# Scan stage of a graph and state-space layer chain: half-size state, another order of the slot, and two added products per slot

## The edit

The state is kept as 128 x 128: head 2j+k of pair j lies on partitions 64k to 64k+63 and columns 64j to 64j+63. With it the two state products of a slot write one half of the partitions each, the products of y with the state become four of 64 x 64 weights, the decay factor of the state becomes a vector per partition and pair, and ScalarE writes the turned rows in one copy of 320 columns in place of two. TensorE issues the group product right behind the turned rows, ahead of the output projection and the sums of squares. VectorE adds the state of chunk q late in slot q, where before it was the first work of slot q+1, and the taps, the gates and the SiLU are moved about. The gates `zs` get a buffer for each parity of the block. The doubled columns are asked for one slot earlier. And in each slot TensorE runs two products of `ident` with `upto` into the columns of y that the first real product (start=True) then overwrites; nobody reads them.

```diff
@@ -879,7 +879,8 @@
         upto = k.sb("upto", [P, P])
         dt = k.sb("dt", [P, NT, HM])
         cum = k.sb("cum", [P, NT * HM])
-        decay = k.sb("decay", [P, 2, NT, HM])
+        decay = k.sb("decay", [P, NT, HM])
+        whole = k.sb("whole", [P, NT, 2])
         crow = k.sb("crow", [P, CROW_RING, HM * P])
         erow = k.sb("erow", [P, EROW_RING, 2, P])
         HALO = TAPS - 1
@@ -890,7 +891,7 @@
         xs = k.sb("xs", [P, 2, 2, BLK])
         bc = k.sb("bc", [P, 2, BLK])
         cc = k.sb("cc", [P, 2, BLK])
-        hs = k.sb("hs", [P, 2, DI])
+        hs = k.sb("hs", [P, 2, 2 * PM])
         ps_r = k.ps("r", [P, 2, BLK])
         names = ("raw_ps raw_ready conv_done tanh_done xs_ready exp_done g_ps x_ps "
                  "gap_ready gm_ready mx_ready cd_ready xrow_ready xdt_ready xdec_ready y_ps st_ps hd_ready hs_ready "
@@ -1193,9 +1194,13 @@
                         act.dma_start(cum_d[v, :, :].rearrange("(s r) l -> r s l", s=2), cumt[:, v, :, :]
                                       ).then_inc((cum_out, exp_out)[v], 16)
                     act.wait_ge(sums_ps, 3)
-                    for i in range(2):
-                        nc.scalar.activation(decay[:, i, :, :], sums_at(1 + i)
-                                             .rearrange("p (t h) -> p t h", h=HM), ACT.Exp).then_inc(exps, 1)
+                    nc.scalar.activation(decay[:, :, :], sums_at(1).rearrange("p (t h) -> p t h", h=HM),
+                                         ACT.Exp).then_inc(exps, 1)
+                    for half in range(2):
+                        rows = slice(half * S, (half + 1) * S)
+                        nc.scalar.activation(whole[rows, :, :], sums_at(2)[rows, :]
+                                             .rearrange("p (t j k) -> p t j k", j=2, k=2)[:, :, :, half],
+                                             ACT.Exp).then_inc(exps, 1)
                     for g in range(1, G):
                         tanh(act, 0, g)
 
@@ -1335,12 +1340,12 @@
             gm = s.sb("gm", [P, 2, P])
             mx = s.sb("mx", [P, 2, HM, P])
             cd = s.sb("cd", [P, 2, 2, P])
-            xrow = s.sb("xrow", [P, 2, DI + 3 * S])
+            xrow = s.sb("xrow", [P, 2, DI + S])
             xdt = s.sb("xdt", [P, 2, DI])
             xdec = s.sb("xdec", [P, 2, DI])
-            hd = s.sb("hd", [P, DI])
+            hd = s.sb("hd", [P, 2 * PM])
             zt = s.sb("zt", [P, BLK])
-            zs = s.sb("zs", [P, 2, BLK])
+            zs = s.sb("zs", [P, 2, 2, BLK])
             y = s.sb("y", [P, 2, 2, BLK])
             sq = s.sb("sq", [P, 2, BLK])
 
@@ -1356,9 +1361,8 @@
             def heads(v):
                 return v.rearrange("p (h d) -> p h d", h=HM)
 
-            def b_places(q):
-
-                return xrow[:, q % 2, DI:].rearrange("p (k s) -> p k s", k=3)[:, 0::2, :]
+            def by_pair(v):
+                return v.rearrange("p (j d) -> p j d", j=2)
 
             def place(q):
 
@@ -1384,7 +1388,7 @@
                     for i in range(2, NT):
                         load_gaps(sp, i)
                         load_decays(sp, i)
-                        if i % TB == 1 and i > TB:
+                        if i % TB == 0:
                             double_columns(sp, i // TB)
 
                 @block.gpsimd
@@ -1403,16 +1407,15 @@
                                                 ALU.mult).then_inc(sem["xdt_ready"], 1)
                         pool.wait_ge(sem["xdt_ready"], i + 1)
                         nc.gpsimd.tensor_tensor(heads(xdec[:, p, :]), heads(xdt[:, p, :]),
-                                                per_head(decay[:, 0, i, :]), ALU.mult).then_inc(sem["xdec_ready"], 1)
-
-                    nc.gpsimd.memset(xrow[:, :, DI + S:DI + 2 * S], 0.0).then_inc(sem["cleared"], 1)
+                                                per_head(decay[:, i, :]), ALU.mult).then_inc(sem["xdec_ready"], 1)
+
                     scale_rows(0)
                     for q in range(NT - 1):
 
                         if q > 0:
                             pool.wait_ge(sem["hs_ready"], q)
-                        nc.gpsimd.tensor_tensor(heads(hd[:, :]), heads(hs[:, q % 2, :]), per_head(decay[:, 1, q, :]),
-                                                ALU.mult).then_inc(sem["hd_ready"], 1)
+                        nc.gpsimd.tensor_tensor(by_pair(hd[:, :]), by_pair(hs[:, q % 2, :]),
+                                                whole[:, q, :].unsqueeze(2).to_broadcast([P, 2, PM]), ALU.mult).then_inc(sem["hd_ready"], 1)
                         scale_rows(q + 1)
 
                 @block.scalar
@@ -1439,8 +1442,7 @@
                         if i >= 2:
 
                             act.wait_ge(sem["st_ps"], i - 1)
-                        nc.scalar.activation(xrow[:, i % 2, 0:DI], ps_a[:, 0:DI], ACT.Copy)
-                        nc.scalar.activation(b_places(i), ps_a[:, DI:DI + S].unsqueeze(1).to_broadcast([P, 2, S]),
+                        nc.scalar.activation(xrow[:, i % 2, :], ps_a[:, 0:DI + S],
                                              ACT.Copy).then_inc(sem["xrow_ready"], 1)
 
                     def take_gate(n, g):
@@ -1551,7 +1553,7 @@
                     def add_state(q):
                         dve.wait_ge(sem["st_ps"], q + 1)
                         dve.wait_ge(sem["hd_ready"], q + 1)
-                        nc.vector.tensor_tensor(hs[:, 1 - q % 2, :], hd[:, :], ps_v[:, STATE_AT:STATE_AT + DI],
+                        nc.vector.tensor_tensor(hs[:, 1 - q % 2, :], hd[:, :], ps_v[:, STATE_AT:STATE_AT + 2 * PM],
                                                 ALU.add).then_inc(sem["hs_ready"], 1)
 
                     def add_skip(m, g):
@@ -1568,13 +1570,14 @@
                         dve.wait_ge(sem["skipped"], 2 * m + g + 1)
                         dve.wait_ge(sem["zs_ready"], 2 * m + g + 1)
                         yy = y[:, m % 2, g, :]
-                        nc.vector.tensor_tensor(yy, yy, zs[:, g, :], ALU.mult).then_inc(sem["y_ready"], 1)
+                        nc.vector.tensor_tensor(yy, yy, zs[:, m % 2, g, :], ALU.mult).then_inc(sem["y_ready"], 1)
 
                     def make_gate(n, g):
                         dve.wait_ge(sem["zt_done"], 2 * n + g + 1)
-                        if n > 0:
-                            dve.wait_ge(sem["y_ready"], 2 * (n - 1) + g + 1)
-                        nc.vector.scalar_tensor_tensor(out=zs[:, g, :], in0=zt[:, :], scalar=1.0,
+                        if n >= 2:
+
+                            dve.wait_ge(sem["y_ready"], 2 * (n - 2) + g + 1)
+                        nc.vector.scalar_tensor_tensor(out=zs[:, n % 2, g, :], in0=zt[:, :], scalar=1.0,
                                                        in1=ps_r[:, bank_of("z", n, g), :], op0=ALU.add,
                                                        op1=ALU.mult).then_inc(sem["zs_ready"], 1)
 
@@ -1588,31 +1591,30 @@
                     for q in range(NT):
                         n, r, _ = place(q)
                         taps = [step for m, g in due(q, 1) for step in convolve(dve, m, g)]
-
-                        def tap():
-                            if taps:
-                                taps.pop(0)()
-
-                        if q > 0:
-                            add_state(q - 1)
-                        if n >= 1 and r >= 2:
-                            apply_gate(n - 1, r - 2)
-                        tap()
+                        silus = [(m, g) for g, lag in SILU_LAG for m, f in due(q, lag) if f == g]
+                        for m, g in z_due(q - 1):
+                            make_gate(m, g)
                         if q + 1 < NT:
                             mask_products(q + 1)
-                        for m, g in z_due(q - 1):
-                            make_gate(m, g)
+                        if r == 2:
+                            for m, g in silus:
+                                silu(dve, m, g)
                         if q + 1 < NT:
                             make_mixing(q + 1)
                             decay_columns(q + 1)
                         if n >= 1 and r < 2:
                             add_skip(n - 1, r)
-                        while taps:
-                            tap()
-                        for g, lag in SILU_LAG:
-                            for m, f in due(q, lag):
-                                if f == g:
-                                    silu(dve, m, g)
+                        if r == 3 and taps:
+                            taps.pop(0)()
+                        if q + 1 < NT:
+                            add_state(q)
+                        for step in taps:
+                            step()
+                        if n >= 1 and r >= 2:
+                            apply_gate(n - 1, r - 2)
+                        if r != 2:
+                            for m, g in silus:
+                                silu(dve, m, g)
                     for g in range(2):
```

(23 more changed lines are left out.)

## The computation

```python
x = x + gnn0(layernorm(x), adj)       # attention over an 8192 x 8192 adjacency
x = x + mamba2(layernorm(x))          # the stage that is changed
x = x + adj @ (layernorm(x) * W)
x = x + moe(layernorm(x))             # 8 experts, top 2

# inside mamba2: L = 8192 rows, chunks of 128, 4 heads of 64, state 64 wide
G      = C @ B.T                                      # per chunk, shared by the heads
Y_diag = (G * Lmat[h]) @ xdt[h]                       # per head
states = B.T @ (decay_states[h] * xdt[h])             # 64 x 64 per head
h_next = h * chunk_decay[h] + states                  # the recurrence over the chunks
Y_off  = (C * exp(A_cum[h])) @ h_prev
Y      = (Y_diag + Y_off + xh * D) * silu(z)          # then RMS norm and projection
```

## The kernel as it stood

| | |
|---|---|
| median of 3 runs | 2347.31 us (2338.15 to 2354.11) |
| profiled execution, its own time | 2340.63 us |
| its span | 2338.9 us |
| spans of the eight cores | 2322.1 to 2338.9 us |
| mean granted TensorE clock of the cores | 0.935 to 0.943 |
| PE busy in the span | 2093.1 us (89%) |
| DVE busy in the span | 2088.0 us (89%) |
| ACT busy in the span | 1865.4 us (80%) |
| first to last product that writes the scan's y | 1703.8 to 2065.3 us |

### One profiled run, no edit

How to read it: one execution, slowest core, us unless ns; L and a number is a source line. 1 busy time by engine, 2 the same in 40 slices (tenths; PEclk the granted TensorE clock), 3 DMA queues, 4 the chain that set the end, 5 groups by cost and what they waited for, 6 DMA issues and landing times. The chain is left out here.

```text
span 2338.9 us, 64792 instructions; the slowest of 8 cores (2322.1 to 2338.9 us)
## 1 busy us (share of the span) xinstructions
PE 2093.1 (89%) x27857; PEld 1864.3 (80%) x27857; DVE 2088.0 (89%) x3021; ACT 1865.4 (80%) x2506; POOL 239.4 (10%) x280
## 2 busy tenths in 40 slices
PE   4099999999999999999999999993778999979999
PEld 4099999999999999999999999993646666644465
DVE  6899999999999999999999999996878888875266
ACT  4399999999999999999999999982667777742122
POOL 0000000100010010001001000100334444410000
PEclk8599999999999999999999999996579989889999
DMA  8676665665755656656666566304122322249500
GB/s 257 180 184 174 205 200 195 207 185 199 212 180 202 210 184 206 199 200 187 202 206 194 188 212 200 109 2 136 46 75 83 82 77 83 83 157 315 189 5 5
DMA packets 156633, 375.03 MB, mean 160 GB/s; under 512 B 16741, under 2 KB 60517, under 8 KB 155066
## 3 DMA queue, kind: packets, MB, share of 16 engines
q1 hardware_dynamic: 152922, 369.10, 51.1%
q10 hardware_dynamic: 3424, 1.79, 0.5%
HBM read 361.52 MB, written 5.11 MB: 157 GB/s over the span
## 5 line engine op out<-in xcount | busy, mean ns | idle before, releaser
L697 ACT ACTIVATE att_side<-gat_left,gat_right 128x1024 fp8e4<-128x1024 f32 x1320 | 1385.8, 1137 | 40.8 <-DVE att_sel L791 39.7
L811 PE MATMUL att_ps_v<-gat_vals,att_sel 128*128 128x132 f16 x16384 | 1134.4, 221 | 105.5 <-DVE att_sel L791 92.2
L811 PEld LDWEIGHTS att_ps_v<-gat_vals,att_sel 128*128 128x128 fp8e4 x16384 | 1000.0, 97 | 117.2 <-DVE att_sel L791 104.1
L819 PE MATMUL att_ps_v<-gat_vals,gat_mask 128*128 128x132 f16 x8192 | 697.0, 220 | 0.0
L791 DVE TENSOR_TENSOR att_sel<-att_side,gat_mask 128x1024 uint32<-128x1024 uint32 x512 | 627.0, 1228 | 12.8 <-issue 3.3
L819 PEld LDWEIGHTS att_ps_v<-gat_vals,gat_mask 128*128 128x128 fp8e4 x8192 | 536.3, 96 | 0.0
L775 DVE TENSOR_SCALAR att_side<-gat_left,att_neg_right 128x1024 uint8<-128x1024 f32 x728 | 524.7, 755 | 0.0
L150 DVE TENSOR_SCALAR gat_mask<-gat_adjr 128x2048 uint8<-128x2048 f32 (+1 forms) x273 | 317.7, 1164 | 23.1 <-DMA gat_adjr<-in_adj_w_dram 14.5
L141 POOL TENSOR_TENSOR gat_adjr<-gat_adjr,gat_ident 128x128 f32<-128x128 f32 x64 | 57.7, 906 | 1433.8 <-DMA gat_adjr<-in_adj_w_dram 1433.6
L1007 DVE SCALAR_TENSOR_TENSOR ssm_cv<-ssm_raw,ssm_cw,ssm_cv 128x512 f32<-128x512 f32 x144 | 120.2, 836 | 3.9 <-ACT ssm_raw L994 1.5
L1947 ACT ACTIVATE gnn_th<-gnn_ps_h 128x512 f32<-128x512 f32 (+1 forms) x48 | 28.6, 596 | 96.9 <-PE gnn_ps_h L2152 94.2
(11 more groups left out here) (296 smaller groups left out, 2069.0 us busy)
## 6 DMA issues: line engine op xcount, KB each, us to landing
gat_adjr<-in_adj_w_dram SPq DMA_DIRECT2D x512, 512.0 KB, 5.1
gnn_adjr<-in_adj_own_dram SPq DMA_DIRECT2D x16, 2048.0 KB, 14.8
ssm_crow<-cum_d SPq DMA_DIRECT2D x64, 256.0 KB, 3.4
gat_left<-left_t SPq DMA_DIRECT2D x120, 128.0 KB, 6.2
ssm_erow<-cum_d SPq DMA_DIRECT2D x128, 64.0 KB, 2.6
gat_mask<-in_x_dram SPq DMA_DIRECT2D x4, 1024.0 KB, 11.6
att_d<-att_att SPq DMA_DIRECT2D x8, 512.0 KB, 5.8
rows_xr<-in_x_dram SPq DMA_DIRECT2D x4, 1024.0 KB, 12.1
```

The costliest lines, as they stand in the source:

```text
L697: op = nc.scalar.activation(side[:, step % SIDE_RING, hh, j % ST, :], left[:, run % 2, hh, :], ACT.Sigmoid, bias=right[:, t, h:h + 1], sca ...
L811: nc.tensor.matmul(ps[:, b, hh * HC:(hh + 1) * HC], sel[:, step % SEL_RING, hh, i, b * P:(b + 1) * P].bitcast(F8), vals[:, k * ST + i, pai ...
L819: return nc.tensor.matmul(ps[:, b, 0:COLS].rearrange("p (h x) -> p h x", h=HP)[:, :, HC // 2:HC], masks.place(mask, w * NT + t).squeeze(1) ...
```

## A guess before measuring

No one engine bounds a scan slot of 5.65 us; TensorE and VectorE wait in turn. With floors of about 5.0 us each, it took 5.3 us a slot, 0.35 less, times 64: 22 us, so 2325 us (range 2300 to 2346).

## Timing with the edit

The kernel needs nearly the same time, 0.38% more.

| | before | after |
|---|---|---|
| median, 22 runs each | 2348.5 us | 2354.0 us |
| ratio, after to before | | 1.0038 (95%: 1.0024 to 1.0052) |
| profiled execution | 2340.6 us | 2353.0 us |
| scan, first to last diagonal product, mean of eight cores | 361.1 us (354.3 to 368.0) | 373.3 us (370.5 to 376.4) |
| per slot (63 steps lie between) | 5.73 us | 5.93 us |

The forecast was 2325 us, in a range of 2300 to 2346 us. The kernel became 0.4% slower; between the two profiled executions it is 12 us, and they are in the scan. In some runs one die of the chip ran at a lower clock and the whole took longer; medians hold such runs, ratios leave them out.

The account below looks back on a forecast made before the run.

Parts of the forecast that it names:

- VectorE's waits for the group product and the doubled columns go: Scan: earlier group product and doubled columns should remove most of VectorE's 0.53 us of waiting a slot.
- a meeting of both engines at the state add: Scan, each slot: the new order makes both engines meet while their loads differ, so neither floor is reached; 5.3 us taken.
- The unread products cost 0.4 us of TensorE a slot: Scan, TensorE: four more records, two of them as long as half the block of L1691; about 0.4 us a slot.
- The cheaper state products give back 0.2 us: Scan, TensorE: cheaper state products return about 0.2 of the unread products' 0.4 us a slot.
- TensorE then needs about 5.0 us a slot: Scan: TensorE's need after the change, about 5.0 us a slot at full clock, more where the clock falls.
- The other side: Scan: no clock gained, TensorE's 0.2 us in full, both engines wait; 5.8 us a slot, 2357 us; over 1% slower 0.06.

## Looking back

### Why the prediction was wrong

The forecast was 22 us faster, 2325 us; measured were 0.4% more, 2354 us, with the scan (64 slots, one for each chunk of 128 rows) at 373.3 us in place of 361.1.

**Main cause.** Two parts of the change cost more than the rest gives. The two products that nobody reads take 0.62 us a slot of an engine that is nearly full, and the gate of y stands behind the late state add and two taps, so that TensorE waits some 1.6 us for it in each block. With both undone and all else of the change kept, the scan took 330.0 us and the kernel 2317.3 us, 1.2% faster than before (ratio 0.988, 95%: 0.980 to 0.996): the rest of the change is worth 31 us of scan, and these two took 43 us.

**They hide each other.** With the gate moved to the front alone the scan fell from 373.3 to 363.7 us, since the unread products then fill TensorE (267 of 280 us busy). With the unread products taken out alone it rose to 388.6 us, at a granted clock of 0.84 of full speed; with the gate in front as well the clock was 0.96. Taking the products out with the gate already in front gave 33.7 us (363.7 to 330.0). They pay only where the late gate stands. In the kernel before they bought no clock at all (0.91 with and without) and cost 28 us.

Step by step:

- *VectorE's waits for the group product and the doubled columns go.* Right: both are gone from the list of waits. But VectorE then waited 64.4 us in 46 slots for the state product. The prediction had named a meeting of both engines at the state add and put 0.3 us a slot on it, from about 5.0 to 5.3. This wait is not itself the loss: with the gate in front and no unread products, when the scan was 31 us shorter than before, VectorE still waited 41.1 us in 52 slots there (core 7).
- *The unread products cost 0.4 us of TensorE a slot.* This failed: they take 0.62 us. The price was read off the block of products with the state, and there only half of it was taken: that block has four records a slot (195 in 49 slots), as many as the two unread products have. From its first record to the next group it took 0.55 us.
- *The cheaper state products give back 0.2 us.* This failed too. They give back 0.08 us (0.45 to 0.37), and the compact state makes a projection up to 0.19 us longer (0.86 to 1.05) when it stands between smaller weights, 0.1 us for each such neighbour. In all the compact state costs TensorE some 0.2 us a slot; put alone into the kernel before it made the scan 12.3 us longer. The Trainium skill, TensorEngine Tiling (Array Packing), Key Properties, says that changing the tiling mode drains TensorE. The trace agrees for the projections and the turned rows (0.31 to 0.37 us), but not for the diagonal products: their 128 x 64 weights stand ahead of 128 x 128 ones in the kernel before and of 64 x 64 ones after, and they took 0.59 us in both.
- *TensorE then needs about 5.0 us a slot.* It needs 5.3, up from 4.6: the start was taken some 0.2 too high (5.0 less 0.4 plus 0.2 is 4.8), and the rise, 0.7, was taken as 0.2.
- *No term of the sum was the gate of y.* The prediction saw that the taps and gates move about, but did not ask who waits for the moved gate. This term was left at nothing. In the trace before TensorE never waits for the gate; after, it does, 19.0 us in 46 slots, or 0.41 us a slot. TensorE's 5.3 us and this wait are 5.7 of the 5.93 us that a slot took; the rest was not divided.
- *The clock.* The sum had no term for it. It rose from 0.91 to 0.97; without the unread products it was 0.84, and the scan then lost 27.5 us against before in place of 12.
- *The other side*, 5.8 us a slot and 2357 us because both engines wait at the late state add and TensorE's extra work comes in full, is close to what came in time, in part by luck: it priced the extra work at 0.2 us a slot where it was 0.7, it did not have the wait for the gate, and it took it that the unread products bring no clock, and in this order they did.

What stays open: why the clock falls where it does. Without the unread products it fell right behind nine of ten waits of up to 1.58 us for the gated y; with them, behind two of twelve such waits and just ahead of the end of a third; and with the gate in front and the products kept it still fell, to 0.93 in the mean, though no wait for y was left. Open is also which of the kept parts (group product earlier, state added later, columns doubled earlier, compact state) gives the 31 us: the wide state was not tried with both faults undone.

### What to carry to other kernels

When an operation is moved later on one engine, look up who reads its result and when that reader runs out of other work; here one gate moved behind the state add and two taps cost 1.6 us a block of four slots and, without the unread products, clock as well (0.84 in place of 0.96). Work added to hold a clock up should be tried again after the waits are gone: here it cost 34 us once the gate was in place. And a smaller operand is not a cheaper one by itself: the half-size state lost 12 us of scan in the old order. In the new one, with all else of the change in place, it gained 24 us: there the next group product stands close behind the state add and waited for it in 12 of 46 slots with the half-size state, and in all 43 with the full one.

### What the runs showed of the hardware

**The clock does not follow the busy share.** Over the same 280 us TensorE of core 0 was busy for 249.7 us at a mean clock of 0.97 in the kernel after, 252.5 us at 0.84 without the unread products, and 267.3 us at 0.93 with the gate first. The fullest was not the fastest clocked. The order of the work counted: taking out the unread products lowered the clock by 0.13 with the gate late (0.97 to 0.84) and raised it by 0.03 with the gate in front (0.93 to 0.96).

**GpSimd and VectorE slow each other in some pairs.** The 128 x 256 product that makes the decayed columns, with two operands in SBUF, took 0.83 us beside a GpSimd product, which itself took 1.06 us, and 0.42 us alone, with GpSimd at 0.61. Before:

```profile
1846.14 1.06 POOL L1402 TENSOR_TENSOR scan_xdt<-scan_xrow,ssm_dt 128x256 f32<-128x256 f32 x1
...
1846.64 0.83 DVE L1547 TENSOR_TENSOR scan_cd<-ssm_erow,ssm_cc 128x256 f32<-128x256 f32 x1
```

After:

```profile
1867.75 0.42 DVE L1549 TENSOR_TENSOR scan_cd<-ssm_erow,ssm_cc 128x256 f32<-128x256 f32 x1
1868.28 0.61 POOL L1406 TENSOR_TENSOR scan_xdt<-scan_xrow,ssm_dt 128x256 f32<-128x256 f32 x1 [2.52 <-ACT scan_xrow L1445]
...
1880.08 1.93 DVE L1023 SCALAR_TENSOR_TENSOR ssm_xs<-ssm_th,ssm_cv 128x512 f32<-128x512 f32 x2
1880.52 0.94 POOL L1409 TENSOR_TENSOR scan_xdec<-scan_xdt,ssm_decay 128x256 f32<-128x256 f32 x1
```

In the kernel before the columns took 0.83 us in 41 of 49 slots (core 4), all beside GpSimd, and 0.42 in the 8 others. An overlap of only 0.2 us, in 11 slots of the kernel after, cost them nothing. The new order took the decayed columns out from beside GpSimd for the most part and put the SiLU of the two x groups there (1.01 us in the mean, 0.68 before). VectorE's busy time in a slot fell from 5.07 to 4.63 us, where the prediction had counted on about 5.0. The Trainium skill, GPSIMD Engine Reference, Specifications, says that GpSimd shares its SBUF interfaces with VectorE and contends with instructions that have two SBUF inputs; these rows agree.
